# Projections of attention written head by head into quadrants of partitions, with fp32 scores, in place of trips through DRAM

**Trace summary.** One profiled execution on the slowest core, in us unless ns is written; L12 is line 12 of the kernel. 1 busy time (PEld: TensorE's weight loads), 2 busy tenths in 40 slices (PEclk: granted clock), 3 DMA queues, 4 the chain that ended last, 5 costly groups with the idle time before them and its releaser, 6 DMA issues.

```text
span 203.1 us, 3376 instructions
## 1 busy us (share of the span) xinstructions
PE 151.7 (75%) x1264; PEld 114.0 (56%) x1264; DVE 143.3 (71%) x360; ACT 94.7 (47%) x129; POOL 42.9 (21%) x41
## 2 busy tenths in 40 slices
PE   0453004555796976996487799999999999999992
PEld 0240004244695766995375377767666666777661
DVE  0486554449999999899949858777798555666561
ACT  2129004884699995894434522236423332222220
POOL 1000000119978557696200000000000000000000
PEclk9999555555588555698555999999999999999997
DMA  6967857500389200120000120000000100000001
GB/s 152 299 248 184 179 141 156 139 10 0 113 178 243 87 3 0 55 53 0 5 0 0 55 52 0 3 0 2 0 3 0 52 0 3 2 0 0 5 0 52
DMA packets 7641, 12.55 MB, mean 62 GB/s; under 512 B 3976, under 2 KB 5768, under 8 KB 6952
## 3 DMA queue, kind: packets, MB, share of 16 engines
q1 hardware_dynamic: 7176, 11.49, 21.6%
q10 hardware_dynamic: 448, 0.84, 1.6%
HBM read 9.71 MB, written 2.62 MB: 61 GB/s over the span
## 4 chain that ended last, share of the span: by engine, by line
PE 54%; DVE 24%; DMA 14%; issue 5%; ACT 1%; SPq 0%; ACTq 0%
PE ps L982 15%; PE ps L957 7%; PE ps L959 7%; PE ps L958 7%; DMA QS<-qd 6%; DMA qd<-QT 5%; DVE wl L618 4%; PE ps L880 4%; DVE mx L582 4%; PE ps L970 3%; DMA x_sb<-x 3%; PE ps L896 2%; PE ps L866 2%; DVE Sm L583 2%; PE ps L862 1%
## 5 line engine op out<-in xcount | busy, mean ns | idle before, releaser
L494 ACT ACTIVATE egu<-ps,winv 128x512 f32<-128x512 f32 x34 | 23.4, 688 | 50.8 <-PE ps L959 50.7
L799 DVE SCALAR_TENSOR_TENSOR egu<-ps,winv,egu 128x512 f32<-128x512 f32 x34 | 25.4, 748 | 19.2 <-ACT egu L494 19.2
L982 PEld LDWEIGHTS ps<-eds,egu 128*128 128x128 f32 x272 | 35.4, 192 | 6.2 <-DVE egu L807 1.6
L982 PE MATMUL ps<-eds,egu 128*128 128x128 f32 x272 | 36.3, 276 | 0.5 <-DVE egu L807 0.5
L957 PE MATMUL ps<-xh,wh 128*128 128x512 f16 x68 | 26.1, 384 | 0.0
L958 PE MATMUL ps<-xl,wh 128*128 128x512 f16 x68 | 26.0, 383 | 0.0
L959 PE MATMUL ps<-xh,wl 128*128 128x512 f16 x68 | 26.0, 383 | 0.0
L359 POOL TENSOR_TENSOR Pl<-KS,Ph 128x616 f16<-128x616 f32 x16 | 22.0, 1377 | 14.2 <-ACT KS L403 13.5
L807 DVE TENSOR_TENSOR egu<-egu,ps 128x512 f32<-128x512 f32 x32 | 21.9, 684 | 1.1 <-PE ps L970 0.3
L402 ACT ACTIVATE Ph<-Sm,bias 128x616 f16<-128x616 f32 x16 | 13.1, 818 | 10.0 <-DVE Sm L583 10.0
L880 PE MATMUL ps<-ch,Ph 128*77 128x128 f16 x128 | 14.1, 276 | 4.4 <-POOL Pl L359 1.9
(11 more groups left out here) (116 smaller groups left out, 238.9 us busy)
## 6 DMA issues: line engine op xcount, KB each, us to landing
QS<-qd SPq DMA_DIRECT2D x2, 1152.0 KB
KS<-kd SPq DMA_DIRECT2D x6, 231.0 KB
egu<-eg SPq DMA_DIRECT2D x1, 1088.0 KB, 7.6
egu<-eu SPq DMA_DIRECT2D x1, 1088.0 KB, 9.6
eds<-ed SPq DMA_DIRECT2D x1, 1088.0 KB, 11.8
qd<-QT SPq DMA_DIRECT2D x2, 384.0 KB, 6.4
x_sb<-x SPq DMA_DIRECT2D x4, 128.0 KB, 5.4
od<-QT SPq DMA_DIRECT2D x2, 256.0 KB, 2.0
```

The source lines that it names most:

```text
L494: nc.scalar.activation(sg[:, n % 2], ps[:, n % 2, :], ACT.Silu, scale=winv[:, 0:1]).then_inc(silu_ready, 1)
L799: i = nc.vector.scalar_tensor_tensor(out=up_dst[:, m % 2], in0=ps[:, 2 + m % 2, :], scalar=winv[:, 1:2], in1=sg[:, m % 2], op0=ALU.mult, o ...
L982: last = mm(ps[:, 6, P * r:P * (r + 1)], hw[:, n % 2, P * r:P * (r + 1)], eds[:, u], start=(at == 0 and r == 0), stop=(at == UNITS - 1 and ...
```

**Timings so far.**

| What | Value |
|---|---|
| Median time, three executions | 204.6 us |
| Profiled execution: time, span | 204.91 us, 203.1 us |
| PE busy | 151.7 us (75%) |
| DVE busy | 143.3 us (71%) |
| ACT busy | 94.7 us (47%) |
| POOL busy | 42.9 us (21%) |
| Chain that ended last | PE 54%, DVE 24%, DMA 14%, issue 5%, ACT 1% |
| PE busy, 20 to 30 us | 0.00 us |
| PE busy, 50 to 60, 70 to 80 us | 8.72 us at clock 0.63, 7.14 us at clock 0.50 |
| DVE busy, 60 to 70, 70 to 80 us | 9.80 us, 9.86 us |

**Task.**

```python
q = layernorm(x) @ wq.T; k = ctx @ wk.T; v = ctx @ wv.T      # x (8,128,128), ctx (8,77,128)
q, k, v = (t.reshape(8, 16, -1, 8) for t in (q, k, v))       # the flat memory, 16 heads x 8 lanes
scores = einsum('bhqd,bhkd->bhqk', q, k) / sqrt(8), masked above the diagonal
attn = softmax(scores)
x = x + (attn @ v).reshape(8, 128, 128) @ wproj.T
h = layernorm(x)
x = x + experts(h, topk=8 of 32 in 2 of 4 groups) + shared(h)
```

**Patch.** The three trips through DRAM for q, k and v go, with their splits and reorderings. For each of the 16 head rows (c) and each of four batches (g), one small fp32 multiplication takes 8 weight columns padded to 32 and writes the head's 8 lanes into partitions 32g and up. That is 64 multiplications of 154 columns for all keys, 64 of 77 for the values of each half, and 64 of 128 for the queries of each half. The scores are fp32 products over 8 partitions, two batches' quadrants by turns, in place of bf16 products over 72 partitions. The second half's queries and values are projected inside the chunk loop (FILL). The low parts of the experts' weights, half of which VectorE made, all move to GpSimd. The shared expert comes first, and the buffers that shared memory get their own. The core of the diff:

```diff
-PARTS = 3
-ROWS = PARTS * PARTS * HD
 VC = 3 * HD + 1
+QUAD = 32
+GROUPS = P // QUAD
+KPB = 3
+VPB = 6
+QPB = 4
...
+        wpad = sb("wpad", [P, 3, C, QUAD])
...
-        QT = sb("QT", [P, HALVES, PARTS, TOK], BF16)
-        KT = sb("KT", [P, HALVES, PARTS, KV], BF16)
-        VT = sb("VT", [P, HALVES * KV])
-        res = sb("res", [P, HALVES * KV])
+        QF = sb("QF", [P, HALVES, C, P])
+        KF = sb("KF", [P, HALVES, NKEY])
+        VF = sb("VF", [P, HALVES, NKEY])
...
+        def heads(t):
+            hf, k = t // CHUNKS, t % CHUNKS
+            return hf, 2 * (k // NG), CH * (k % NG)
+
+        def head(t, q):
+            hf, b, h = heads(t)
+            return hf, b + q // CH, h + q % CH
+
+        def key_slots(dst, first, n, fs):
+            return dst[:, fs].rearrange("p f (r c) -> p c f r", c=C)[:, first:first + n]
...
+        WN, W0 = 4, 3
+        WLN, WLOW0 = 8, 4
         LOW_ACT = 3
-        KEYS_ACT = (4, 5)
+        FILL = {0: "x", 1: "q0", 2: "q1", 3: "q2", 4: "q3", 4.5: "v0", 5: "v1", 6: "v2", 7: "vT"}
...
+            def weights_low(j):
+
+                f = j // 2
+                a, b = f * UNITS * P // WLN, (f + 1) * UNITS * P // WLN
+                if j % 2 == 0:
+                    pool.wait_ge(whigh_ready, 1 + f * WN // WLN)
+                    nc.gpsimd.tensor_tensor(wgu[:, :, a:b], wgu[:, :, a:b],
+                                            wfac[:, :].unsqueeze(2).broadcast_to([P, 2, b - a]), ALU.mult)\
+                        .then_inc(wscaled, 1)
+                    pool.wait_ge(wscaled, f + 1)
+                else:
+                    nc.gpsimd.tensor_tensor(wl[:, :, a:b], wgu[:, :, a:b], wh[:, :, a:b], ALU.subtract)\
+                        .then_inc(wlast_ready, 1)
+                    pool.wait_ge(wlast_ready, f + 1)
+
             for t in range(NT):
 
                 pool.wait_ge(exps_ready, t + 1)
@@ -358,40 +335,24 @@
                     pool.wait_ge(pT_psum, t - BUF + 1)
                 nc.gpsimd.tensor_tensor(Pl[:, t % BUF], P32[:, t % BUF], Ph[:, t % BUF], ALU.subtract)\
                     .then_inc(low_ready, 1)
-                if t < 6:
-
-                    b, a = 4 + t // 3, 26 * (t % 3)
-                    e = min(a + 26, SKV)
+                if t == 0:
+                    pool.wait_ge(low_ready, 1)
+                    values(0)
+                if t == 9:
                     pool.wait_ge(low_ready, t + 1)
-                    nc.gpsimd.tensor_copy(KR[:, b, C * a:C * e].rearrange("p (r c) -> p r c", c=C),
-                                          KS[0:ROWS, 1, :, SKV * (b - 4) + a:SKV * (b - 4) + e].rearrange("p c r -> p r c"))\
-                        .then_inc(k1_ordered, 1)
-                    pool.wait_ge(k1_ordered, t + 1)
-                f = WLV + (t - WLOW1) // 2
-                if t >= WLOW1 and f < WLN:
-
-                    a, b = f * UNITS * P // WLN, (f + 1) * UNITS * P // WLN
+                    values(1)
+                if t == 2:
+                    pool.wait_ge(wmax_ready, 2)
+                    nc.gpsimd.partition_all_reduce(wall[:, :], wmax[:, :], P, bass.bass_isa.ReduceOp.max).then_inc(wall_ready, 1)
+                    pool.wait_ge(wall_ready, 1)
+                if t >= WLOW0:
                     pool.wait_ge(low_ready, t + 1)
-                    if (t - WLOW1) % 2 == 0:
-                        pool.wait_ge(whigh_ready, 1 + f * WN // WLN)
-                        nc.gpsimd.tensor_tensor(wgu[:, :, a:b], wgu[:, :, a:b],
-                                                wfac[:, :].unsqueeze(2).broadcast_to([P, 2, b - a]), ALU.mult)\
-                            .then_inc(wscaled, 1)
-                        pool.wait_ge(wscaled, f - WLV + 1)
-                    else:
-                        nc.gpsimd.tensor_tensor(wl[:, :, a:b], wgu[:, :, a:b], wh[:, :, a:b], ALU.subtract)\
-                            .then_inc(wlast_ready, 1)
-                        pool.wait_ge(wlast_ready, f - WLV + 1)
+                    weights_low(t - WLOW0)
+            for j in range(NT - WLOW0, 2 * WLN):
+                weights_low(j)
...
+            for b in range(6):
+                n = min(KPB, C - KPB * b)
+                act.wait_ge(k_psum, b + 1)
+                nc.scalar.copy(key_slots(KF, KPB * b, n, slice(0, HALVES)),
+                               ps[:, b, 0:2 * SKV * n].rearrange("p (c f r) -> p c f r", c=n, f=HALVES)).then_inc(k_copied, 1)
...
+            def values_copied(u):
+                n = min(VPB, C - VPB * u)
+                act.wait_ge(v_psum, u + 1)
+                nc.scalar.copy(key_slots(VF, VPB * u, n, slice(0, 1)),
+                               ps[:, (4, 5, 7)[u], 0:SKV * n].rearrange("p (c f r) -> p c f r", c=n, f=1)).then_inc(v_copied, 1)
+
+            def queries_copied(u):
+                act.wait_ge(q_psum, u + 1)
+                nc.scalar.copy(QF[:, 0, QPB * u:QPB * (u + 1)], ps[:, u, :].rearrange("p (c n) -> p c n", c=QPB)).then_inc(q_act, 1)
+
+            act.wait_ge(xnT_psum, 1)
+            nc.scalar.copy(xnT[:, 0], ps[:, 6, :]).then_inc(xnT_ready, 1)
+            values_copied(0)
+            queries_copied(0)
+            queries_copied(2)
             magnitudes(0, s_eg)
...
+            values_copied(1)
             act.wait_ge(consts_set, 1)
             exps(0)
+            values_copied(2)
             exps(1)
+            magnitudes(1, s_eu)
...
+            def queries_copied(hf, u):
+                v.wait_ge(q_psum, 4 * hf + u + 1)
+                nc.vector.tensor_copy(QF[:, hf, QPB * u:QPB * (u + 1)],
+                                      ps[:, MISC if hf else u, :].rearrange("p (c n) -> p c n", c=QPB)).then_inc(q_dve, 1)
+
+            def filled(what):
+                if what == "x":
+                    v.wait_ge(xnT_psum, 2)
+                    nc.vector.tensor_copy(xnT[:, 1], ps[:, MISC, :]).then_inc(xnT_ready, 1)
+                elif what == "vT":
+                    all_of(values_high(1))
+                elif what[0] == "q":
+                    queries_copied(1, int(what[1]))
+                else:
+                    u = int(what[1])
+                    n = min(VPB, C - VPB * u)
+                    v.wait_ge(v_psum, 4 + u)
+                    nc.vector.tensor_copy(key_slots(VF, VPB * u, n, slice(1, 2)),
+                                          ps[:, MISC, 0:SKV * n].rearrange("p (c f r) -> p c f r", c=n, f=1))\
+                        .then_inc(v1_copied, 1)
...
+            v.wait_ge(wpad_zero, 1)
+            for k in (1, 2, 0):
+                nc.vector.tensor_copy(wpad[:, k, :, 0:HD], wat[:, k].rearrange("p (c e) -> p c e", c=C)).then_inc(wpad_ready, 1)
...
+            def keys_or_values(k, fs, bank, first, n, done):
+
+                m = SKV * (fs.stop - fs.start)
+                for c in range(first, first + n):
+                    for g in range(GROUPS):
+                        last = mm(ps[QUAD * g:QUAD * (g + 1), bank, m * (c - first):m * (c - first + 1)]
+                                  .rearrange("p (f r) -> p f r", r=SKV),
+                                  wpad[:, k, c], ctx_sb[:, fs, SKV * g:SKV * (g + 1)], start=True, stop=True)
+                last.then_inc(done, 1)
+
+            def values(hf, u):
+                keys_or_values(2, slice(hf, hf + 1), MISC if hf else (4, 5, 7)[u], VPB * u, min(VPB, C - VPB * u), v_psum)
+
+            def queries(hf, u, bank):
+                for c in range(QPB * u, QPB * (u + 1)):
+                    for g in range(GROUPS):
+                        last = mm(ps[QUAD * g:QUAD * (g + 1), bank, P * (c - QPB * u):P * (c - QPB * u + 1)]
+                                  .rearrange("p (x n) -> p x n", n=NH),
+                                  wpad[:, 0, c], xnT[:, hf].rearrange("p (x n) -> p x n", n=BH)[:, :, NH * g:NH * (g + 1)],
+                                  start=True, stop=True)
+                last.then_inc(q_psum, 1)
...
+            def values_turned(hf):
+
                 for h in range(NH):
-                    i = nc.tensor.transpose(ps[0:SKV, 4 + h // 8, 64 * (h % 8):64 * (h % 8) + 64],
-                                            VR[:, SKV * h:SKV * (h + 1)], identf[0:B * HD, 0:B * HD])
+                    i = mm(ps[0:SKV, 6 + hf, QUAD * h:QUAD * (h + 1)].rearrange("p (g e) -> p g e", e=HD),
+                           VF[:, hf, SKV * h:SKV * (h + 1)],
+                           identf.rearrange("p (g x) -> p g x", g=GROUPS)[:, :, 0:HD], start=True, stop=True)
                 i.then_inc(vT_psum, 1)
 
+            def fill(at):
+                what = FILL.get(at)
+                if what == "x":
+                    pe.wait_ge(v_copied, 3)
+                    pe.wait_ge(xn_ready, 2)
+                    rows_turned(1, MISC)
+                elif what == "vT":
+                    pe.wait_ge(v1_copied, 3)
+                    values_turned(1)
+                elif what and what[0] == "q":
+                    u = int(what[1])
+                    if u == 0:
```

(236 more changed lines are left out.)

54 lines of the change are left out of this document (3 added, 51 removed).

**Predicted.** The prediction took the queries' path, a DRAM store and load back ahead of the first scores, to bound the kernel. It summed 204.6 - 20 (start) + 6 (loop) to about 190 us, range 179 to 204.

**After the run.** The edit cost 6.6% of the run time.

The changed kernel takes 218.41 us (median of four executions, 216.07 to 221.65) against 204.41 us. The ratio is 1.0661, with a 95% interval of 1.0555 to 1.0768. Each ratio here leaves out the executions that took over 1.5% longer than the fastest of their kernel (here the one of 221.65 us), while the medians take in all.

The account below looks back on a forecast made before the run.

Parts of the forecast that it names:

- The start: Before the loop: without the queries' DRAM store and load, first scores come at about 22 us, 20 us earlier.
- the four column quadrants work together: At the start: if they do, keys, first values and queries together take some 10 to 14 us.
- The scores: In the chunk loop on TensorE: fp32 scores cost about 0.3 us a chunk more than bf16 at full clock.
- more at half clock: In the chunk loop: fp32 scores' extra cost exceeds about 0.3 us a chunk at half clock; no size given.
- the 6 us booked on the loop: In the sum: 6 us added for the loop, with the second half's projections.
- The second half's projections: In the chunk loop on TensorE: they cost about 6 us.
- The loop: VectorE gets lighter: drops 9.0 us of low weight parts and a query split, gains about 7 us of copies.
- GpSimd has room: In the loop: GpSimd takes four more weight slices beside chunks of 1.4 us and has room.
- The expert stage stays: After the loop: the expert stage is unchanged, with no term in the sum.
- The named way to slower: Quadrants do not overlap: start about 35 us of TensorE, loop over 20 us more, about 222 us; slower's chance 0.15.

**Why the prediction was wrong.**

The forecast was 190 us, faster; the kernel came out at 218.4 us. **The main cause is that the scores are fp32 products.** With the scores in bf16 and nothing else changed the kernel took 204.3 us, level with the kernel before; with GpSimd's reduction also put back before the loop it took 196.8 us, while that reduction alone left it at 217.95 us. The fp32 scores thus cost 14 to 21 us in a loop that TensorE now bounds (94.1 of 103.7 us busy, before 52.4 of 68.4). That is their cost with what follows from it: with both undone the granted clock in the loop was 0.83 in place of 0.65, and the bf16 scores kept the 8 rows, the two quadrants and the step of 16 elements, so none of these is the cause by itself. The other half of the work added to TensorE in the loop is projections: of 41.7 us, the scores are 21, the second half's projections 14.2 and the first half's values 7.2.

- **The start, said to bring 20 us: right.** The first scores stand at 21.0 us, 21 us earlier. That the four column quadrants work together was right too: 64 key products took 6.35 us, where one after the other they would take 17.1 us at the price of the expert stage's fp32 products. The Trainium skill, TensorEngine Tiling (Array Packing), Key Properties, says that different tiles can load weights and multiply in parallel. The trace agrees, and so does the run that took the two row quadrants of the scores one after the other: eight products went from 1.9 to 2.9 us (the PSUM banks no longer alternated there either).
- **The scores, said to cost 0.3 us a chunk more at full clock: this step failed.** They cost 1.3 us more, 1.90 us against 0.59 us for the eight of a chunk, 21 us in 16 chunks. Each of the eight is two load and multiply pairs, sixteen a chunk. At the expert stage's full clock price (0.89 us for eight pairs) sixteen, two at a time, are 0.89 us, the 0.3 us more that were forecast. At half clock the experts' gate product (fp32, 128 weight columns, 32 moving ones, 1.90 us for eight pairs), which the prediction read too, makes them 1.9 us, 1.3 more. It said "more at half clock", but the 6 us booked on the loop left no room for that, and the loop runs mostly at half clock (granted clock 0.62 before, 0.64 after). Few rows make a pair little cheaper: at half clock a pair over 8 rows, one quadrant after the other, took 0.181 us (2.90 us for sixteen), a pair of the gate's product over 128 rows 0.237 us (1.90 us for eight). The two also differ in the moving columns (77 against 32) and in the step of the weights. The Trainium skill, TensorE: Matmul & The Clock Gate, LDWEIGHTS (loading the stationary operand), says that the time of a load goes by the columns and not by the rows; the runs agree in direction, a sixteenth of the rows saves a quarter. At full clock the forecast failed for another reason: the group got no cheaper there (1.90 against 1.95 us), because the query columns are read at a step of 16 elements. From consecutive addresses, with other queries but the same counts, the eight took 1.12 us in place of 1.96 by the timeline at full clock, and 1.99 us, as before, at half. On the chain that is 1.05 us at full clock, 0.46 above the bf16 ones: the prediction left the step out, and without it its 0.3 us would have been near. The four executions of that kernel, 204.63 to 215.6 us, spread too far to price the step in the whole kernel.
- **The second half's projections, said to cost 6 us: mis-sized.** They hold TensorE for 14.2 us in the loop (6.88 queries, 3.85 values, 2.38 and 1.06 for turns), and the first half's values another 7.2 us between the second and the third chunk's scores. Without the second half's the kernel still took 212.95 us, slower than the one before, so they are not enough to explain the outcome. But in two stretches of the loop the granted clock lay at 0.50 in that run where it had been 0.67 and 0.78, so their price at an equal clock was not measured, and why the clock stayed low is open.
- **The loop, said to get lighter on VectorE: the wrong engine.** The prediction allowed 6 us for the loop and its end; it grew by 35.3 us. With the two undoings together (bf16 scores, reduction before the loop) it still took 77.5 us, 9.1 more than before. VectorE's busy time in that stretch went from 61.1 to 60.6 us, and from 56 to 105 us only 0.7 us of it were on the chain. A TensorE at 77% leaves 16 us of room in 68 us, and the change brought 41.7 us of work.
- **"GpSimd has room": right for the weight slices, wrong for the reduction.** GpSimd was busy 44.3 us of the loop's 103.7. But the change also moved its reduction of the weights' maxima into the third chunk, which the prediction left out, and that stops it for 5.7 us before and 7.1 us behind. It stayed hidden here: TensorE was late itself and waited only 0.93 us; with bf16 scores it waited 8.9 us. The Trainium skill, GPSIMD Engine Reference, Instruction dispatch, puts the loading of code for the first call of a freshly loaded kernel at about 6 us with no visible instruction. Gaps of that size are what the trace shows; that they are code loads no row shows.
- **The expert stage stays: right,** 92.5 us from its first product to the end before, 92.4 us after.
- **The named way to slower,** quadrants that do not overlap, gave about the right time (222 us) for the wrong reason: the quadrants did overlap.

**What to carry to other kernels.**

When a change moves work from DMA to TensorE, add up TensorE's busy time in the stretch that follows and compare it with its idle time there, chunk by chunk, before the gain at the start is booked. A product over few rows still pays for its weight columns, here in fp32 in two passes: price it by the nearest row with the same columns and type. A second bottleneck can lie hidden behind the first, so pair the undoings: here bf16 scores alone gave about 14 us, the early reduction alone 0.5 us, both together about 21 us.

**What was not expected of the hardware.**

- With 128 fp32 weight columns read at a step of 16 elements, the eight score products take the same time at either clock: 1.90 us at granted clock 1.00 and 1.95 us at 0.50. Without the step they take 1.12 and 1.99 us by the timeline.
- TensorE was busy without a pause for 30 us at a granted clock of 0.50 from 60 to 90 us when the second half's projections were left out, while with them the clock was 0.78 in the same stretch. Why is open.
- GpSimd's reduction takes 0.37 us and, in the third chunk, stops the engine for some 13 us, 5.7 before and 7.1 behind. Ahead of the loop the gap behind it is there too (6.96 us) but lies where GpSimd had little else to do: its first piece of the loop starts 1.4 us later (31.34 against 29.92 us).
